# A long convolution's lower-left square by three block products with a masked copy onto x, and trimmed rank products with stacked adapter rows

**Profiler page.** How to read it: one execution, slowest core, us unless ns; L and a number is a source line. 1 busy time by engine, 2 the same in 40 slices (tenths; PEclk the granted TensorE clock), 3 DMA queues, 4 the chain that set the end, 5 groups by cost and what they waited for, 6 DMA issues and landing times. The chain is left out here.

```text
span 2508.6 us, 37682 instructions
## 1 busy us (share of the span) xinstructions
PE 2418.4 (96%) x11826; PEld 2051.1 (82%) x11827; DVE 928.6 (37%) x1450; ACT 463.2 (18%) x583; POOL 550.4 (22%) x483
## 2 busy tenths in 40 slices
PE   8968999999999999999979999999999989999999
PEld 6857888888888888888868888888888868888888
DVE  4335333333233333333221121212111147777776
ACT  3113122112222222122121111111111111111111
POOL 2001111111011111111034050415000034444443
PEclk9988999999999999999989999999999989999999
DMA  4243333223333333333334353344333356566564
GB/s 172 92 147 101 82 86 79 72 49 76 81 85 80 81 83 83 81 85 80 101 104 152 100 164 95 126 134 134 92 94 98 84 177 216 210 208 218 202 219 164
DMA packets 246167, 300.21 MB, mean 120 GB/s; under 512 B 152563, under 2 KB 175476, under 8 KB 246132
## 3 DMA queue, kind: packets, MB, share of 16 engines
q1 hardware_dynamic: 86980, 176.80, 22.4%
q10 hardware_dynamic: 154032, 105.93, 15.4%
q0 software_dynamic: 5120, 17.04, 2.0%
HBM read 191.14 MB, written 108.56 MB: 119 GB/s over the span
## 5 line engine op out<-in xcount | busy, mean ns | idle before, releaser
L1357 PE MATMUL p_x<-w_hi,x_hi 128*128 x1040 | 405.9, 390 | 13.5 <-DVE x_lo L1310 13.5
L1358 PE MATMUL p_x<-w_lo,x_hi 128*128 x1040 | 405.6, 390 | 0.0
L1359 PE MATMUL p_x<-w_hi,x_lo 128*128 x1040 | 405.5, 390 | 0.0
L1052 PE MATMUL p_out<-x_hi,m_hi 128*128 128x512 f32 x1024 | 403.9, 394 | 0.0
L1053 PE MATMUL p_out<-x_lo,m_hi 128*128 128x512 f32 x1024 | 399.6, 390 | 0.0
L1054 PE MATMUL p_out<-x_hi,m_lo 128*128 128x512 f32 x1024 | 399.5, 390 | 0.0
L1357 PEld LDWEIGHTS p_x<-w_hi,x_hi 128*128 128x128 f32 x1040 | 195.9, 188 | 54.6 <-issue 13.9
L1358 PEld LDWEIGHTS p_x<-w_lo,x_hi 128*128 128x128 f32 x1040 | 195.9, 188 | 40.8
L1359 PEld LDWEIGHTS p_x<-w_hi,x_lo 128*128 128x128 f32 x1040 | 195.8, 188 | 40.9
L1533 PE MATMUL p_y<-t_hi,u_hi 128*128 128x512 f32 (+3 forms) x768 | 226.5, 349 | 0.5 <-DVE u_lo L1476 0.5
L1054 PEld LDWEIGHTS p_out<-x_hi,m_lo 128*128 128x128 f32 x1024 | 192.8, 188 | 40.6
(11 more groups left out here) (268 smaller groups left out, 3054.2 us busy)
## 6 DMA issues: line engine op xcount, KB each, us to landing
x_dram<-x_out ACTq DMA_DIRECT2D x258, 256.0 KB, 3.1
x_raw<-x_dram SPq DMA_DIRECT2D x132, 256.0 KB, 2.8
x_raw<-xt_dram SPq DMA_DIRECT2D x64, 512.0 KB, 6.2
x_raw<-x_dram SPq DMA_DIRECT2D x64, 512.0 KB, 4.8
t_raw<-kpad_dram SPq DMA_DIRECT2D x64, 512.0 KB, 5.7
out_dram<-out_sb ACTq DMA_DIRECT2D x64, 512.0 KB, 5.0
w_raw<-w2t_dram POOLq DMA_DIRECT2D x32, 512.0 KB, 3.9
pa_raw<-pa_dram SPq DMA_DIRECT2D x124, 72.0 KB, 2.0
```

The costliest lines, as they stand in the source:

```text
L1052: pe.matmul(out, w_hi, v_hi, start=start, stop=False)
L1357: pe.matmul(out, x_hi[:, k, :], hi, start=(k == 0), stop=False)
L1358: pe.matmul(out, x_hi[:, k, :], lo, start=False, stop=False)
L1359: last = pe.matmul(out, x_lo[:, k, :], hi, start=False, stop=(k == KB - 1))
```

**Starting point.**

| what | value |
| --- | --- |
| median of 3 runs | 2503.58 us |
| lowest, highest | 2502.79, 2505.2 us |
| span of the profiled execution | 2508.6 us |
| PE busy | 2418.4 us (96%) |
| DVE busy | 928.6 us (37%) |
| ACT busy | 463.2 us (18%) |
| POOL busy | 550.4 us (22%) |
| DMA | 300.21 MB, mean 120 GB/s |

**Task.**

```python
# layer 0: dense, plus a top-2 mixture of 8 rank-16 adapters
logits = einsum('btd,ed->bte', x, Wr) + 5 * one_hot(language)
gates = softmax of the two largest logits, at their experts
x = x + einsum('btd,od->bto', x, W) + 2 * einsum('bter,bte,eor->bto', einsum('btd,erd->bter', x, A), gates, B)
# layer 1: dense, plus the rank-16 adapter of each batch (32 adapters)
x = x + einsum('bti,oi->bto', x, W1) + b1 + 2 * (x @ lora_A[adapter]) @ lora_B[adapter]
# layer 2: the dense matrix of each batch's expert (8 matrices)
x = x + einsum('bsi,boi->bso', x, weight[expert])
# layer 3: a causal convolution of length 1024 along the last axis, one kernel K[h] for each of 64 steps
K = 2 * Re(sum_n Ct[h, n] * exp(dtA[h, n] * l))
y = causal_convolution(x, K) + x * D[h]
x = x + y * (arange(1024) < length[batch])
```

**Modification.** In layers 0 and 1 the columns of the rank products are laid out as two adapter pairs on either side of the fixed columns, and each 128 tokens are multiplied with the window that holds their own pair: 168 columns for each part, where it was 200. The adapters' output rows are stacked: a block of 128 rows holds the high part of four adapters beside the low part of the same four, and each half of the tokens is multiplied with its own block, by the high and by the low part of the ranks. These are four products of 256 columns for a block of output features, where there were three of 512. GpSimd makes the high parts of these rows, VectorE the low parts. The gates' and adapters' products of block 0 come after the main products of block 1. The loads of the next x are issued ahead of those of the adapter rows, and ScalarE splits all of x ahead of its first output block.

In layer 3 the two triangles of 512 features are multiplied as before. The square under them, of 512 by 512, is done by three products of quarter blocks: the difference of the first two quarters of the input by one strip (`p_m`), whose result is added to the third quarter of the output and subtracted from the fourth, and two further products with sums of two parts of the kernel, which are made in the phase of layers 0 and 1 by four more small products a tile and stored beside the kernel rows. A strip is 1408 columns wide, where it was 1024. D + 1 takes the place of D, so that the convolution holds x as well; ScalarE copies x, turned round, to the output tile, and VectorE copies the convolution over it where the mask is set. The transposed input has one buffer of PSUM in place of two.

```diff
-TW = FW + TB // 2 * RANK
+PW = 2 * RANK
+TW = FW + 2 * PW
+WIN = FW + PW
+HALF_TOK = TOK // 2
...
-KROW = 1152
+KROW = 2304
+QOFF = 1152
+MID = D // 4
+TSTRIP = 3 * MID
+QSTRIP = 5 * P
+QUARTERS = 3 * QN // 4
...
                 def ahead(t, par):
                     slots = adapters_of(t)
+                    load_x(t, par)
                     load_pa(t, slots)
-                    load_x(t, par)
                     load_b(t, slots)
...
+                        pairs = [[by_token[:, half, :, part, cols:cols + PW].rearrange("p k (b r) -> p b k r", r=RANK)
+                                  for part in range(2)] for cols in (0, PW + FW)]
+                        of_pair = [raw[:, 2 * n:2 * n + 2, 0:KB, :] for n in range(2)]
+                        last_hi, last_lo = [part[:, half, :].rearrange("p (a b r) -> p a b r", a=2, r=RANK)
...
-                    pool.tensor_scalar(b_hi[:], w_raw[:], 1.0, 0.0, ALU.mult, ALU.add).then_inc(b_hi_ready, 1)
-                    pool.wait_ge(b_hi_ready, t + 1)
-                    pool.tensor_tensor(b_lo[:], w_raw[:], b_hi[:], ALU.subtract).then_inc(b_ready, 1)
+                    for half in range(2):
+                        rows = slice(half * P // 2, (half + 1) * P // 2)
+                        pool.tensor_scalar(b_both[rows, half, :], w_raw[rows, :], 1.0, 0.0, ALU.mult, ALU.add
+                                           ).then_inc(b_hi_ready, 1)
+                        pool.wait_ge(b_hi_ready, t * 2 + half + 1)
+                        pool.sem_inc(pool_passed, 1)
...
+                    pool.dma_start(io["kpad"][bass.ds(t * HT, HT), first:first + TSTRIP].rearrange(
+                        "h (q r) -> q h r", q=QUARTERS), qout).then_inc(k_stored, 16)
+                    pool.wait_ge(k_stored, 32 * (t + 1))
...
-                        dve.tensor_tensor(ranks1_by_token[:, s, half * 64:(half + 1) * 64], bank[:, FW:TW],
-                                          with_lo[:, FW:TW], ALU.add).then_inc(tok_taken, 1)
+                        twice = ranks1_by_token[:, s, :].rearrange("p (a c) -> p a c", a=2)
+                        dve.tensor_tensor(twice[:, :, s % 2 * PW:(s % 2 + 1) * PW],
+                                          bank[:, None, pair].to_broadcast([P, 2, PW]),
+                                          with_lo[:, None, pair].to_broadcast([P, 2, PW]), ALU.add
+                                          ).then_inc(tok_taken, 1)
...
+                def b_lo(t):
+                    for half in range(2):
+                        rows = slice(half * P // 2, (half + 1) * P // 2)
+                        others = slice((1 - half) * P // 2, (2 - half) * P // 2)
+                        dve.wait_ge(b_hi_ready, t * 2 + half + 1)
+                        dve.tensor_tensor(b_both[others, half, :], w_raw[rows, :], b_both[rows, half, :], ALU.subtract
+                                          ).then_inc(b_ready, 1)
...
+                        window = by_token[:, s * 2 // SUB, :, :, s % 2 * PW:s % 2 * PW + WIN]
                         if s % 2 == 0:
+                            pe.wait_ge(pa_ready, t * 6 + (s * 3 // 2 + 6))
                         pe.wait_ge(tok_taken, t * (2 * SUB) + 2 * s + 2)
                         for k in range(KB):
                             def with_hi():
-                                return pe.matmul(p_tok[s % 2][:, 0:2 * TW], x_hi[:, k, tokens], both_parts[:, k, :],
+                                return pe.matmul(p_tok[s % 2][:, 0:2 * WIN], x_hi[:, k, tokens], window[:, k],
                                                  start=(k == 0), stop=(k == KB - 1))
                             if k < KB - 1:
                                 with_hi()
-                            pe.matmul(p_tok[s % 2][:, 0:TW], x_lo[:, k, tokens], both_parts[:, k, 0:TW],
+                            pe.matmul(p_tok[s % 2][:, 0:WIN], x_lo[:, k, tokens], window[:, k, 0],
                                       start=False, stop=False)
...
+                        last = pe.matmul(p_gt[0:QUARTERS, (HT + h) * RN:(HT + h + 1) * RN], qcoef[:, h, :],
+                                         turns[:, 0, h, :], start=True, stop=True)
...
-                    three(p_h1[:], ba_hi[:], ba_lo[:], g_parts[par][0][:], g_parts[par][1][:],
-                          stop=True).then_inc(ranks_done, 1)
+                    for half in range(2):
+                        tokens = slice(half * HALF_TOK, (half + 1) * HALF_TOK)
+                        last = three(p_h1[:, tokens], ba_hi[:, half, :], ba_lo[:, half, :],
+                                     g_parts[par][0][:, tokens], g_parts[par][1][:, tokens], stop=(half == 1))
+                    last.then_inc(ranks_done, 1)
+                def add_ranks(t, par, o):
+                    cols = slice(o * P, (o + 1) * P)
+                    three(p_out[o % 4][:], m_hi[:, KB, cols], m_lo[:, KB, cols], g_parts[par][0][:], g_parts[par][1][:])
+                    if o == 0:
+                        pe.wait_ge(h1_ready, t + 1)
+                        pe.wait_ge(b_ready, t * 2 + 4)
+                    for half in range(2):
+                        tokens = slice(half * HALF_TOK, (half + 1) * HALF_TOK)
+                        for part in (h1_hi, h1_lo):
+                            last = pe.matmul(p_out[o % 4][:, tokens], b_both[:, half, cols], part[:, tokens],
+                                             start=False, stop=(half == 1 and part is h1_lo))
+                    last.then_inc(out_done, 1)
                 def tile(t, par, ahead=True):
                     x_hi, x_lo = x_parts[par]
@@ -1127,12 +1188,10 @@
                         for k in range(KB):
                             three(out, m_hi[:, k, cols], m_lo[:, k, cols], x_hi[:, k, :], x_lo[:, k, :],
                                   start=(k == 0))
-                        three(out, m_hi[:, KB, cols], m_lo[:, KB, cols], g_parts[par][0][:], g_parts[par][1][:])
-                        if o == 0:
-                            pe.wait_ge(h1_ready, t + 1)
-                            pe.wait_ge(b_ready, t + 2)
-                        three(out, b_hi[:, cols], b_lo[:, cols], h1_hi[:], h1_lo[:], stop=True
-                              ).then_inc(out_done, 1)
+                        if o == 1:
+                            add_ranks(t, par, 0)
+                        if o > 0:
+                            add_ranks(t, par, o)
...
-        p_u = [ps(f"p_u{i}", [P, KB * P]) for i in range(2)]
+        p_u = ps("p_u", [P, KB * P])
         p_y = [ps(f"p_y{i}", [P, D]) for i in range(2)]
+        p_m = [ps(f"p_m{i}", [P, HALF]) for i in range(2)]
...
+                def load_x(h, slot):
+                    sp.wait_ge(straight, h + 1)
+                    sp.dma_start(x_sb[:, slot, :],
...
+                def load_t(h, par):
                     sp.wait_ge(t_ready, h + 1)
-                    sp.dma_start(t_raw[:, t_slot, :],
+                                 io["toeplitz"][bass.ds(h, 1), :, 0:TSTRIP].rearrange("a p c -> p (a c)")
+                                 ).then_inc(t_loaded[par], 16)
+                    sp.dma_start(t_raw[:, par, TSTRIP:TQ],
+                                 q_strips[bass.ds(h, 1)].rearrange("a p c -> p (a c)")
+                                 ).then_inc(t_loaded[par], 16)
...
                 def u_hi(h, par):
                     act.wait_ge(turned, h + 1)
                     act.wait_ge(y_done, h + 1)
-                    act.copy(u_parts[par][0][:].rearrange("p k b -> p (k b)"), p_u[par][:]
+                    act.wait_ge(d_ready, h + 1)
+                    act.copy(v_raw[:], p_u[:, MID:2 * MID]).then_inc(v_taken, 1)
+                    act.copy(u_parts[par][0][:].rearrange("p k b -> p (k b)"), p_u[:]
                              ).then_inc(u_hi_ready, 1)
-                def store(h, par):
-                    act.wait_ge(out_ready, h + 5)
+                def straighten(h, slot, n):
+                    act.wait_ge(x_loaded[slot], 16 * n)
+                    act.wait_ge(stored[slot], 16 * n)
+                    act.copy(out_sb[:, slot, :].rearrange("p (k c) -> p k c", c=P),
+                             x_sb[:, slot, :].rearrange("p (k c) -> p k c", c=P)[:, :, ::-1]).then_inc(straight, 1)
+                def d_hi(h, par):
+                    act.wait_ge(d_taken, h + 1)
+                    act.copy(d_parts[par][0][:].rearrange("p j b -> p (j b)"), d_raw[:]).then_inc(d_hi_ready, 1)
+                def take_mid(h, par):
+                    act.wait_ge(mid_done, h + 1)
+                    act.wait_ge(out_ready, h * 2 + 2)
+                    act.copy(mid[:, par, :], p_m[par][:, 0:MID]).then_inc(mid_copied, 1)
...
                 def u_lo(h, par):
                     dve.wait_ge(u_hi_ready, h + 1)
-                    dve.tensor_tensor(u_parts[par][1][:].rearrange("p k b -> p (k b)"), p_u[par][:],
+                    dve.wait_ge(v_taken, h + 1)
```

(183 more changed lines are left out.)

116 lines of the change are left out of this document (52 added, 64 removed).

**After the run.** The kernel now needs 3.4% less time.

The changed kernel took 2420.31 us (2419.4 to 2420.66, 4 runs), the kernel before beside it 2504.39 us: a ratio of 0.9662, 95% interval 0.9648 to 0.9676. It is 84 us faster; 2404 us was forecast, in a range of 2385 to 2432. Beside other runs the kernel before took up to 2510 us, so times are compared with the changed kernel's or through ratios.

A forecast was written before the change was run, and what follows sets the result against it. TensorE was taken to bound both changed phases. Gains of 42 + 2 (layer 3), 23 (rank products), 28 (stacked rows) and 12 (x first), less 7 of added work, made 100 us: 2404 us, range 2385 to 2432.

The forecast's parts named there:

- forecast at 44 us: Layer 3: 42 us from cheaper products in the square over 64 steps, plus about 2 from the last step's shorter end.
- 23 for the rank products: Layers 0 and 1: narrower pairs of rank products save 1.4 us a tile, 23 us in all.
- 28 for the stacked rows: Layers 0 and 1: four products at 0.117 us replace three at 0.23, saving 0.22 us for each of 128 blocks.
- 12 for the wait: Layers 0 and 1: loading x first removes most of the 16 us PE waited for x_lo, 12 us.
- 7 lost: Cost of the added small kernel products and the longer first split, about 7 us.
- Layer 3's square: Layer 3: eighteen products of 256 columns replace twelve of 512, saving 0.66 us a step, 42 us over 64 steps.
- a shorter end: Layer 3: the shorter end of the last step adds about 2 us of gain.
- The step that failed: Layers 0 and 1: a pair of rank products falls from 0.29 us at 600 columns to about 0.245 at 504.
- The fear that the adapter rows would come late: Layers 0 and 1: adapter rows queued behind x may reach the rank products late, taking back 10 us or so.
- another engine outlast layer 3's step: Layer 3: small steps or wider strip outlast TensorE; at 9.5 us a step, kernel about 2575 us; slower had chance 0.04.

**Why the prediction was right, and where its sum was off.**

**The direction and the bound were right.** TensorE bounds both phases, and the gain is what it no longer has to do or wait for. The main cause is its shorter work in three places: putting each back cost 34 us (layer 3's square whole, 2454.8 us), 25 us (three products of 512 columns for the adapters' rows, 2445.8 us) and 12 us (200 columns in the rank products, 2432.6 us) over the changed kernel's 2420 to 2421. With x loaded first as the only change to the kernel before, 22 us of its 2509 went. The four make 93 us; the whole is 84 to 89 us. The small kernel products, the longer splits and the later gates' and adapters' products of block 0 were not run by themselves; the rest leaves some 4 to 9 us for them and for overlap between the parts.

**Where the 16 us between 2404 and 2420 lie.** Layer 3 was forecast at 44 us and gave 33: that is 11 of them. Layers 0 and 1 were forecast at 23 for the rank products, 28 for the stacked rows, 12 for the wait and 7 lost, 56 us together, and their stage fell by 56 (1077 to 1021). That match is luck: the rank products gave 12 and the stacked rows 25, and x loaded first made up for them with 22. The other 5 us are within what the kernel before varied from one comparison to another (2504.4 to 2510.1 us).

**Layer 3's square was forecast at 42 us and a shorter end at 2; the layer gave 33.** With all of the old layer 3 the kernel took 2453.8 us. The sum put eighteen products of 256 columns at 0.117 us each, 2.1 us, in place of twelve of 512 at 0.23, 2.76. Both were too low. The old square took 2.90 us (4.76 us with the first triangle, 2205.83 to 2210.59, less the 1.86 that the second took by itself, to 2212.45). The new products take 2.29: the six of the middle product 0.80 us (2154.63 to 2155.43), the twelve behind the triangles 1.49 (2159.20 to 2160.69), the first of them 0.17. With the second triangle 0.06 us longer, the step fell by 0.58 us, not 0.66, which is 37 us over the 64 steps. The Trainium skill, "TensorE: Matmul & The Clock Gate", section "What a matmul computes", names the weight load as an instruction of its own, separate from the product; the trace agrees, with a load beside every product here. Around the products of 128 columns the loads start 0.11 us apart (2157.00, 2157.11, 2157.22), and so do the products, but for the first of a group, whose next follows after 0.06 us. It looks as if such a product were too short to cover the next load; no run changed the loads alone, so this stays a reading of the trace.

Two things at the ends of layer 3 were wrong in the sum. The start, at nothing in it, grew by 4.7 us: from the first transpose to the first product it takes 10.0 us (1964.4 to 1974.4), before 5.3 (2020.4 to 2025.7), as the second transposes wait for the single PSUM buffer (3.03 us) and the wider strip is loaded and split. And the end shrank by 0.3 us, not 2: from the last product's start to the end of the span 5.6 us, before 5.9. With the square whole and the masked copy kept it was 4.8, so the copy does shorten the end; the two additions of the middle product that stand ahead of it (0.43 and 0.42 us, from 2413.45) take most of that back.

**The rank products were forecast at 23 us and gave 12.** The step that failed scaled a pair of products with its columns, 504/600 of 0.29 us, to 0.245. A pair takes 0.27: the wider product fell by little, from 0.20 to 0.19 us, and the narrower from 0.09 to 0.08. A tile's 32 pairs went from 9.5 to 8.5 us, which would make 16 us over the tiles; with 200 columns put back the kernel lost 12, and its trace has 9.4 us a tile in the 15 tiles of the stage, 13 us.

**The stacked rows were forecast at 28 us and gave 25.** The price of 0.117 us for 256 columns held (610.17 to 610.28, and 0.12 for the others). The three products of 512 columns that went were priced at 0.23 us each and stood 0.227 apart in that stage.

**The earlier x was priced as a wait of 12 us; it is what lets the rest count.** As the only change to the kernel before it gave 22 us: 16 us of waits for x_lo went, and with them two stretches, 6.8 us together, at half the clock, which is 3.4 us more. In the changed kernel its loss costs 68 (2489.7 us with the old order of x against 2421.5, and 2490.5 with the order of the loads alone turned back). The timeline of one tile of the changed kernel with the old order shows why. TensorE reaches the rank products 0.5 us sooner, as three blocks ahead of them are shorter (19.8 us after the tile's start, before 20.4), and x is issued 10.3 us after the start of the tile, before 9.1, as GpSimd's splits in front of it are more. A wait of 1.1 us so becomes one of 2.9, and all such waits 41 us. Behind it, as behind all but the first of the fourteen long waits (2.3 to 3.3 us), the granted clock reads 0.50, the lower of its two levels, 1.2 GHz. The stage of layers 0 and 1 took 1092 us (208.9 to 1301) with x late and 1021 with x early: 41 us are waits, and the other 30 are the clock's: it stood at the lower level for 61 us, of which about half is lost (0.97 over the stage, 1.00 with x early). The Trainium skill, the same page, section "HAM oscillation — how this bites in real kernels", describes bursts that each begin at the lower clock because each has a wait for a load ahead of it; by that the late x costs more than its waits, and the trace agrees, with 71 us of the stage for 41 us of waits.

**The fear that the adapter rows would come late, and take back some 10 us, did not come true.** They now stand behind x on the queue, and in one tile their first half was split by 614.3 us, four before its products (618.44), and the second half by 621.2, 1.5 before its own (622.7). Nothing waited for them but the first tile, ahead of the stage, as before (21.1 us, before 19.7). Nor did another engine outlast layer 3's step: VectorE had 1.8 us to spare and GpSimd 2.2.

**What to carry to other kernels.**

Price a shorter product by the distance between starts at that width in that place; behind narrow products the distance no longer falls with the columns (0.11 us for 128 columns here, 0.12 for 256). When TensorE's work ahead of a wait is cut, look at once for what it then waits for: a load issued behind another engine's work can take most of the gain back, and waits can halve the clock behind them (13 of 14 waits of 2.3 to 3.3 us did here, and 2 of 12 of 0.7 to 2.5). Moving such a load first is worth far more together with the cut than by itself (68 against 22 us here).

**What the runs showed of the hardware.**

VectorE's operations with two inputs in SBUF were far longer while GpSimd was splitting. The low part of a difference, 128 x 256, took 0.41 us at the start of the layer with GpSimd idle and 1.48 us in the middle of it, beside GpSimd's 3.2 us subtraction:

```profile
1969.22 0.41 DVE L1611 TENSOR_TENSOR d_lo<-d_raw,d_hi 128x256 fp32r<-128x256 f32 x1
...
2155.66 3.24 POOL L1530 TENSOR_TENSOR t_lo<-t_raw,t_hi 128x1408 fp32r<-128x1408 f32 x1
...
2156.58 1.22 DVE L1606 TENSOR_TENSOR u_lo<-p_u,u_hi 128x1024 fp32r<-128x1024 f32 x1
...
2157.71 1.48 DVE L1611 TENSOR_TENSOR d_lo<-d_raw,d_hi 128x256 fp32r<-128x256 f32 x1
```

The subtraction for u_lo has one input in PSUM (p_u). It ran wholly within GpSimd's and took 1.22 us, as with GpSimd idle (1.21 at 1968.09).

The reversed addition of the kernel before, with both inputs in SBUF, shows the same as the first: 3.1 us on average, and 1.23 us for the last one, when GpSimd had ended. So its cost was not the reversed reading. The Trainium skill, "SBUF — State Buffer", section "SBUF: two separate sides", has VectorE with two SBUF inputs and GpSimd take one pair of ports in turn, each for a whole instruction; the trace agrees, as the long operation ended at 2159.19 us, 0.29 us behind GpSimd's (2158.90). TensorE hardly waited for any of it: in layer 3 of the kernel before it stood 0.5 us for VectorE once the layer had begun.
